# A four-layer attention stack in two groups of samples: where the first group's later layers stand in the engines' orders

### What does this kernel compute?

```python
x = layer0(x, ctx)   # norm over a sample, 8 heads of 64, 256 queries and keys: softmax(q k) v, projection, residual
x = layer1(x, ctx)   # norm, token shift, five lerps, k v r g and a decay, recurrence over 64 tokens,
                     #   group norm, gate, projection; norm, token shift, feed-forward; residuals
x = layer2(x, ctx)   # norm, self-attention (16 heads of 16); norm, cross-attention; norm, MLP with gelu
x = layer3(x, ctx)   # one attention to the context, x + alpha * delta
# all in float32, x is (64, 64, 256)
```

### What does the change do?

The counters of norms, attentions and a few other steps (`OWN`) become one semaphore for each group. Thus a group's count of them no longer depends on the other's. On GpSimd the memsets are no stream of turns any more; they run ahead of everything. TensorE's first turn of `main(0)` waits for layer 0's first two pairs by name. `WIDE` gives the same numbers (24 uses, 32 heads) as before. All four tables of turns are new. In TensorE's, layer 0's second half now has 33 of the first group's 74 steps beside it or ahead of it (as far as its layer 1's output projection), where it had 71; the other 41 alternate with the 71 steps of the second group. On VectorE 47 of the first group's 87 steps stand ahead of the second group's first one, where 83 did; on ScalarE 18 of 48, where 46 did.

```diff
+WIDE = 2
+G_USES = len(USES) * WIDE // ALL
-G_USES = len(USES) // NG
+OWN = ("ln_var", "ln_rstd", "ln_xh", "ln_T", "ln_out", "plus", "s_p", "mskd", "mbias", "sub", "pexp", "pt_p", "pt_a", "pt_v",
+       "av_p", "cx", "cxT_p", "cxT", "ao_p", "ao", "qkv_p", "q_T", "rkv_p", "ctx_p", "ctx_x", "gn_p")
 TURNS = dict(tensor=(
-        (1, 1), (4, 1), (3, 1), (4, 1), (2, 1), (4, 4), (2, 2), (4, 1), (2, 1), (4, 1), (3, 2), (4, 2), (5, 2), (4, 1), (5, 47), (4, 1), (5, 5),
-        (4, 1), (5, 17),
+        (3, 1), (2, 1), (4, 1), (2, 1), (3, 1), (2, 1), (3, 2), (5, 1), (4, 1), (5, 1), (4, 1), (5, 1), (4, 1), (5, 1), (4, 1), (5, 12), (4, 1),
+        (5, 6), (4, 1), (5, 1), (4, 2), (5, 2), (4, 1), (5, 4), (4, 2), (5, 1), (4, 4), (5, 1), (4, 2), (5, 2), (4, 1), (5, 1), (4, 2), (5, 4),
+        (4, 1), (5, 1), (4, 6), (5, 2), (4, 1), (5, 5), (4, 1), (5, 1), (4, 2), (5, 3), (4, 5), (5, 8), (4, 2), (5, 1), (4, 1), (5, 8), (4, 1),
+        (5, 1), (4, 1), (5, 3),
...
+        of_second = {n: new_sem(n + "1") for n in OWN}
         def on(g, name):
-            return sem[name]
+            return of_second[name] if g and name in OWN else sem[name]
         def at(g, name, k):
-            return sem[name], max(0, g * PER[name] + k)
+            return on(g, name), max(0, k if name in OWN else g * PER[name] + k)
...
+                if g == 0:
+                    pe.wait_ge(l0_x1, WIDE)
                 turn(g, R[g][0], xh[g], "ln_T", ("ln_xh", 1))
...
-            def constants():
-                pool.memset(nhalf[:], -0.5)
...
+            pool.memset(nhalf[:], -0.5)
...
-            in_turns((constants(), l0_norms(), l0_divide(), main(0), main(1)), TURNS["gpsimd"])
+            in_turns((l0_norms(), l0_divide(), main(0), main(1)), TURNS["gpsimd"])
```

More of the change, by code:

```diff
@@ L72 @@
 USES = [u for pair in range(ALL) for u in l0_uses(pair)]
-G_USES = len(USES) // NG
+WIDE = 2
+G_USES = len(USES) * WIDE // ALL
 HEADS = [(n, 2 * j + e) for what, n, j in USES if what == "s" for e in range(2)]
-G_HEADS = len(HEADS) // NG
+G_HEADS = len(HEADS) * WIDE // ALL
 TURNED_BY_ACT = [i % 4 != 3 for i in range(len(HEADS))]
@@ L98 @@
 )
+OWN = ("ln_var", "ln_rstd", "ln_xh", "ln_T", "ln_out", "plus", "s_p", "mskd", "mbias", "sub", "pexp", "pt_p", "pt_a", "pt_v",
+       "av_p", "cx", "cxT_p", "cxT", "ao_p", "ao", "qkv_p", "q_T", "rkv_p", "ctx_p", "ctx_x", "gn_p")
 TURNS = dict(
     tensor=(
[11 rows of a table removed]
[12 rows of a table added]
     ),
     scalar=(
[8 rows of a table removed]
[8 rows of a table added]
     ),
     gpsimd=(
-        (0, 1), (1, 1), (2, 3), (1, 1), (0, 1), (2, 31), (3, 1), (0, 1), (2, 2), (3, 3), (2, 2), (3, 2), (2, 10), (3, 2), (2, 1), (3, 1), (2, 1),
-        (3, 2), (2, 2), (3, 2), (2, 1), (3, 2), (2, 1), (3, 2), (2, 1), (3, 2), (2, 5), (3, 2), (2, 4), (4, 22),
+        (0, 1), (1, 7), (0, 1), (1, 29), (2, 1), (1, 3), (2, 2), (1, 1), (2, 1), (1, 2), (2, 1), (1, 5), (2, 1), (1, 17), (2, 1), (3, 7), (2, 6),
+        (3, 1), (2, 2), (3, 1), (2, 4), (3, 5), (2, 2), (3, 8),
     ),
     vector=(
[9 rows of a table removed]
[11 rows of a table added]
     ),
@@ L1042, in _ @@
             GT = nc.gpsimd.tensor_tensor
-            def constants():
-                pool.memset(nhalf[:], -0.5)
[L1046 to L1062, removed]
+            pool.memset(nhalf[:], -0.5)
+            pool.memset(eps16[:], EPS / 16).then_inc(const_p, 1)
+            pool.memset(wsh[0][:, :, :, 0:1], 0.0).then_inc(const_p, 1)
+            for g in range(NG):
+                pool.memset(vbd[g][:], 0.0)
+                last = pool.memset(vbd2[g][:], 0.0)
+            last.then_inc(const_p, 1)
+            pool.wait_ge(const_p, 3)
+            for g in range(NG):
+                for v in (vbd, vbd2):
+                    pool.memset(v[g][0:L, :, :, 0, D2:KV], 1.0)
+                    last = pool.memset(v[g][L:P, :, :, 1, D2:KV], 1.0)
+            last.then_inc(const_p, 1)
+            pool.wait_ge(const_p, 4)
             def l0_norms():
```

### What does the profiler show before the change?

The page is one execution under the profiler, slowest core; times in us unless marked ns, Lnnn a source line. Parts: engine busy times, 40 slices in busy tenths (PEclk is TensorE's granted clock), DMA queues, the critical chain, the costliest instruction groups (busy, mean ns, idle before and its releaser), DMA issues.

```text
span 448.0 us, 6454 instructions; the slowest of 8 cores (441.7 to 448.0 us)
## 1 busy us (share of the span) xinstructions
PE 344.1 (77%) x2430; PEld 241.0 (54%) x2430; DVE 221.9 (50%) x489; ACT 179.7 (40%) x487; POOL 122.2 (27%) x128
## 2 busy tenths in 40 slices
PE   3888998966999877869678996898636557549693
PEld 2755665634766444656446674586225346326482
DVE  1465545465378956368485404349742245363202
ACT  1277677643354473465346622042203132121222
POOL 0053562454601150343273500500000131150100
PEclk9999999997999998998999998599865785765588
DMA  7969300000000000000000000000000000000000
GB/s 168 262 205 308 121 1 1 1 2 0 0 2 1 1 1 0 1 0 2 2 0 1 1 0 1 0 2 0 0 2 0 0 1 0 1 0 25 1 0 25
DMA packets 6511, 12.82 MB, mean 29 GB/s; under 512 B 3408, under 2 KB 5584, under 8 KB 5968
## 3 DMA queue, kind: packets, MB, share of 16 engines
q1 hardware_dynamic: 6480, 12.40, 9.6%
HBM read 11.87 MB, written 0.52 MB: 28 GB/s over the span
## 4 chain that ended last, share of the span: by engine, by line
PE 49%; issue 20%; DVE 17%; ACT 6%; POOL 5%; DMA 2%; SPq 1%; DVEq 0%; POOLq 0%; ACTq 0%
PE psum L467 7%; PE psum L525 6%; PE psum L508 6%; PE psum L490 6%; PE psum L777 4%; DVE av L1337 4%; PE psum L784 3%; PE psum L531 2%; ACT p L872 2%; DVE av L1343 2%; PE psum L461 2%; DVE nm L1229 2%; PE psum L519 2%; DMA fold_w<-in_wts_dram 2%; PE psum L631 1%
## 5 line engine op out<-in xcount | busy, mean ns | idle before, releaser
L1075 POOL TENSOR_TENSOR p<-p,rs 128x512 f32<-128x512 f32 x64 | 66.6, 1060 | 99.8 <-DVE rs L1237 99.8
L872 ACT ACTIVATE p<-psum,nm 128x256 f32<-128x256 f32 x128 | 59.3, 477 | 26.8 <-DVE nm L1229 22.2
L1229 DVE TENSOR_REDUCE nm<-psum 128x2 f32<-128x512 f32 x64 | 41.9, 680 | 20.8 <-PE psum L467 20.5
L490 PE MATMUL psum<-wts,p 128*128 128x128 f32 x256 | 41.8, 294 | 4.3 <-ACT pt L829 2.5
L467 PE MATMUL psum<-c_n,q 64*128 64x256 f32 x128 | 40.6, 442 | 4.3 <-ACT p L872 3.3
L467 PE MATMUL psum<-c_w,q 64*128 64x256 f32 x128 | 40.7, 443 | 3.2 <-ACT p L872 3.2
L490 PEld LDWEIGHTS psum<-wts,p 128*128 128x128 f32 x256 | 29.9, 148 | 21.1 <-issue 15.5
L829 ACT ACTIVATE pt<-psum 128x512 f32<-128x512 f32 x48 | 28.5, 599 | 31.5 <-PE psum L490 31.4
L1080 POOL TENSOR_TENSOR rstd<-ve,nhalf 128x2 f32<-128x2 f32 x10 | 7.0, 696 | 125.4 <-DVE ve L1267 125.4
L508 PE MATMUL psum<-pt,v 128*64 128x256 f32 x256 | 34.8, 398 | 0.8 <-ACT pt L829 0.8
L467 PEld LDWEIGHTS psum<-c_n,q 64*128 64x128 f32 x128 | 23.9, 207 | 9.9 <-ACT p L872 4.9
(11 more groups left out here) (204 smaller groups left out, 661.3 us busy)
## 6 DMA issues: line engine op xcount, KB each, us to landing
wts<-in_wts_dram SPq DMA_DIRECT2D x1, 3072.0 KB, 17.9
wts<-in_wts_dram SPq DMA_DIRECT2D x1, 2240.0 KB, 18.0
wts<-in_wts_dram SPq DMA_DIRECT2D x1, 1664.0 KB, 10.0
wts<-in_wts_dram SPq DMA_DIRECT2D x1, 1536.0 KB, 10.8
fold_w<-in_wts_dram SPq DMA_DIRECT2D x2, 384.0 KB, 6.2
x_n<-in_x_dram SPq DMA_DIRECT2D x4, 128.0 KB, 4.4
c_n<-in_ctx_dram SPq DMA_DIRECT2D x4, 128.0 KB, 4.6
c_w<-in_ctx_dram SPq DMA_DIRECT2D x4, 128.0 KB, 4.7
```

The source lines that it names most:

```text
L490: last = tr(turn_bank(i)[:, kt * C + qt * P:kt * C + (qt + 1) * P], p0[:, i % 4, qt, kt * P:(kt + 1) * P], ident)
L872: last = A(p0[:, i % 4, qt, :], use_banks(u)[e][:, qt * C:(qt + 1) * C], ACT.Exp, bias=nm0[:, i % 8, qt:qt + 1], accum_out=rs0[:, i % 8, q ...
L1075: GT(p, p, rs0[:, i % 8].unsqueeze(2).to_broadcast([P, 2, C]), ALU.mult).then_inc(l0_div, 1)
L1229: V.tensor_reduce(nm0[:, i % 8, :], two(use_banks(u)[e]), AX, ALU.max, negate=True).then_inc(l0_max, 1)
```

### How fast was the old version?

| | before |
|---|---|
| median of 3 | 450.17 us (449.56 to 451.26) |
| profiled execution | 449.9 us; span of its slowest core 448.0 us |
| spans of the cores | 441.7 to 448.0 us |
| TensorE matmul busy | 344.1 us, 77% |
| VectorE, ScalarE, GpSimd busy | 50%, 40%, 27% |
| TensorE's granted clock, mean of the cores | 0.874 to 0.889 |
| the chain that ended last, by engine | PE 49%, issue 20%, DVE 17%, ACT 6%, POOL 5% |

### Did it help?

Run time went down by 19.0%.

The kernel went from 450.72 us (median of four, 449.56 to 459.38) to 365.39 us (median of four); the ratio is 0.810, with a 95% interval of 0.806 to 0.814. The profiled execution after took 365.37 us, its slowest core 363.5 us; the forecast was 411 us, 397 to 432.

A forecast was written before the change was run, and what follows sets the result against it. The prediction took TensorE's in-order queue to bound layer 0's stretch and a chain of dependent steps the rest. Layer 0's end at 222 us plus a 188 us tail gave 410 us; it predicted 411 us, range 397 to 432.

The forecast's parts named there:

- TensorE's queue bounds the stretch with layer 0, and a chain of dependent steps the tail: Whole kernel: TensorE's in-order queue busy 136.52 of 165 us beside layer 0, then dependent steps, busy 71.29 of 115 us.
- The work that leaves layer 0's stretch, put at 35 us: Some 38 first-group TensorE steps move beside the second group's layers 1 and 2, leaving 101.5 of 136.5 us beside layer 0.
- A density of 0.83 kept in layer 0's stretch: Layer 0's stretch: 101.5 us of work at the old density takes 122 us, ending near 222 instead of 265 us.
- the sum of 410 us: Whole kernel: layer 0's end at 222 us plus a tail of 188 us.
- A tail of 188 us, from 145 us of work at a density of 0.77: After layer 0: 124.4 us of work, taken as 110 with the clock partly recovered, plus 35 moved; length about as now.
- Memsets and semaphores off the path: The memsets put first and the extra semaphores were claimed to lie off the path that sets the time.
- The risk of a tail of 205 us by two chains that delay each other, and of layer 0 ending at 250 us: Strongest counter-case: layer 0 held by its softmax chain and first group's layer 1; 455 us in all; chance of slower 0.05.

### Why was the prediction wrong?

The direction and the mechanism were right; the gain was 85 us where 40 were forecast, and the terms that were mis-sized are the work and the density (TensorE's busy share) of layer 0's stretch, and the work and the density of the tail. **The main cause of the measured gain is that the first group's last 41 TensorE steps (layer 1's feed-forward, both attentions, the MLP, layer 3) now run in the waits of the second group.** One change shows it: with the new orders kept, but all 41 steps put ahead of the second group's first one, the kernel took 480.65 us instead of 365.39. The lengths of the stretches agree. With 36 of the steps beside layer 0, and an older order of layer 0's own steps, its stretch was 72.5 us longer (170.5 against 98.0 us). With nothing beside them the 41 steps took 105.5 us. Beside the second group they cost nothing visible: its stretch is 165.5 us with them, 177.5 us before with only the end of the first group beside it, and 176.1 us with nothing beside it.

Point by point:

- **TensorE's queue bounds the stretch with layer 0, and a chain of dependent steps the tail: right.** TensorE is busy 90.43 of 98.0 us beside layer 0 after the change. The second group with nothing beside it leaves TensorE idle 62.5 of 176.1 us.
- **The work that leaves layer 0's stretch, put at 35 us: wrong, it measured 51.6 us (142.02 to 90.43).** The prediction scaled the second group's last 71.29 us by the clocks, which gives 71.29 x 0.69 / 0.96 = 51.2 us, and was right so far. It then took off 16 us for the part of the MLP and layer 3 that ran after 265 us. That part is only some 7 us: 4.2 us of the MLP's second matmul, most of it before layer 0's end, and 2.7 us of layer 3. All of the MLP's first matmul lay before 265 us. Against this the prediction cut the stretch at 265 us, and left out the 5.5 us of matmuls between there and 270.5 us, layer 0's end. Together it kept 101.5 us of work where 90.43 stayed.
- **A density of 0.83 kept in layer 0's stretch: wrong, it rose to 0.92.** With the attentions beside layer 0 TensorE was idle 21.4 us from 150 to 262 us; without them, 4.3 us from 150 us to layer 0's end, and 7.6 instead of 28.5 us in the whole stretch. These two terms, 11.1 us of work (101.5 less 90.43) and 13 us of idle time (20.5 assumed, 7.6 measured), put layer 0's end at 198 us, where 222 was forecast: 24 of the 46.5 us by which the sum of 410 us missed the span of 363.5 us. How much of the idle time went with the moved steps, and how much with a better order of what stayed, was not tried apart.
- **A tail of 188 us, from 145 us of work at a density of 0.77: wrong, it was 165.5 us, from 135.8 us at 0.82.** The clock came back almost entirely (0.95), where the prediction took it as recovered in part. This is the other 22.5 us: 9.2 us too much work (145 less 135.8) and 13.3 us too much idle time (43 us assumed, 29.7 us measured). That the work was missed by no more is luck, since two errors offset each other: the moved work was 16.6 us too small (35 for 51.6), and what was there already 26 us too large (110 taken; 135.8 less the moved 51.6 leaves 84).
- **Memsets and semaphores off the path: right but for 3.2 us.** With them and the old orders the kernel took 448.59 us against 451.81.
- **The risk of a tail of 205 us by two chains that delay each other, and of layer 0 ending at 250 us: neither happened.** In the tail TensorE's wait ahead of the turns after norms was 2.0 us for both groups, 14.1 us for the second alone.

What the clock does in this: the same 2430 entries of TensorE lost 35.1 us of busy time, 34.7 of them in the tail (170.5 to 135.8 us). It is a consequence of the overlap: the second group ran at a clock of 0.72 with nothing beside it and at 0.95 with the first group's 41 steps beside it. And it counts in the length. When the second group ran alone and 54 matmuls whose result nobody reads were put in its waits, the clock of the cores went from 0.83-0.84 to 0.88-0.90 and the kernel from 480.65 to 471.41 us. That time is the one execution of four in which all cores were alike; in the profiled one the second group's part took 164.8 to 165.7 us on the five cores at 0.882 or more, and 174.1 to 174.5 us on every core without the added matmuls. With 113 of them the clock in that stretch went from 0.72 to 0.88 and the group's own matmuls from 113.6 to 91.7 us, but they outlasted the waits and the kernel was about 3 us slower than without (483.04 to 484.58 against 480.25 to 481.18). The Trainium skill ("TensorE: Matmul & The Clock Gate", Part 1: The HAM clock gate) says that the low clock is the default and that activity releases it; these runs agree (0.72 in that stretch with TensorE busy 65% of it, 0.88 at 83%).

So the 84.5 us of span divide into 49.4 us of idle TensorE time that disappeared and 35.1 us of shorter matmuls. Without the overlap neither comes: the kernel with all 41 steps ahead of the second group has layer 0's short stretch (97.5 us) and took 480.65 us, where the kernel before, measured beside it, took 451.81 us.

### What carries over to other kernels?

When two work streams share the engines, put the latency-bound parts of one beside the latency-bound parts of the other, not beside the part that already keeps TensorE over 80% busy: here the stretch with layer 0 was 72.5 us longer with the steps in it (36 of them, and layer 0's own steps in the older order), while the second group's, where TensorE is busy 65% of the time on its own, was no longer with them than without. The Trainium skill ("Perfetto Trace Analysis", Optimization Strategy) says that regimes with different most-contended engines may gain from interleaving; here both regimes have TensorE as their busiest engine (90.43 of 98.0 us and 113.62 of 176.1 us), and what told them apart was its idle share. When you size such a move, count the work by the instructions that really lie in the stretch, and take for the receiving stretch the durations at the clock it will have when it is full.

### What did the runs show of the hardware that was not expected?

Added work can make a kernel faster: 54 matmuls whose result is not used, in the waits of a group that ran alone, took 9.2 us off in one execution of four (471.41 against 480.65 us). In the other three (479.8 to 480.6 us) only part of the cores gained. The dose matters, since 113 of them cost about 3 us: an added 128x256 float32 matmul (two entries in the trace) was busy 56.3 / 113 = 0.50 us.

And an overlap has to lie where the idle time is. With 17 of the first group's 41 steps ahead of the second group, and the other 24 beside the second group's later part only, the second group's layer 1 ran at a clock of 0.77 and the kernel took 421.35 us, 56 us more than with all 41 spread over the tail, though the 17 steps alone took only 47.6 us. Some 7 us of the 56 are two cores that ran longer at a lower clock: the other six spanned 407.4 to 412.2 us, where the kernel with all 41 spread had 357.8 to 363.5 us.
